# Mamba block with a per-channel FFN: A's rows loaded from GpSimd's queue, GpSimd's fills reordered, and tile 14's turn and the last G moved in the tail

## The chip, the cores and the metric

One Trainium2 chip, all 8 cores, each with its own part of the tokens and no exchange between them. The metric is the device time in microseconds of the slowest core. The kernel before took 760.48 us (median of 3 runs, 759.25 to 761.03).

## What is computed

`x` is (32 sequences, 512 tokens, 256 channels), f32. Two residual blocks follow each other:

```
u     = layernorm(x);  xn = layernorm(u) * ln_w + ln_b
dtr, B, C = split(xn @ w_xproj, 64, 64, 64)
delta = softplus(dtr @ w_dt + b_dt);   A = -exp(A_log)          # 256 x 64
h_t   = exp(delta_t * A) * h_(t-1) + (delta_t * xn_t) * B_t      # scan over 512 tokens
y_t   = sum over the 64 states of h_t * C_t
x1    = x + (y + u * Dp) @ w_out
s     = layernorm(x1) @ Win + bin                                # 64 values
g     = sum over 16 of relu(s * W1 + b1) * W2, + b2              # per s, 16 hidden units
out   = x1 + g @ Wout + bout
```

## The kernel before

**Tiles, chunks, units.** A core has 4 sequences of 512 tokens, cut into 16 tiles of 128 tokens; a tile is two chunks of 64 tokens. The scan runs with 128 rows (two halves of the states' index times the 64 states) and 128 channel columns. Each chunk is 8 units of 16 channels x 64 tokens: TensorE makes the exponents of a unit from `delta_rows` and `a_rows` (L574), ScalarE takes the exponential into `decay` (L782, a ring of 4), and VectorE scans the unit (L972, `tensor_tensor_scan`). Meanwhile TensorE makes the next chunk's scan inputs delta*x*B, 8 tokens at a time, from `b_rows` and `dx_rows` (L593), and ScalarE places them in `state` (L769); it also sums y of the chunk before (L632). delta, dx and B are split in three bf16 parts, written to DRAM and loaded again as rows (6 parts, three times over: 18 rows in each of 4 row groups), since the matmul wants them that way; A's rows are made in the same way, once.

**Steps.** `run_steps` goes through r = -3 to 17. In step r each engine works on several tiles in fixed slots 0 to 15 (two chunks of 8 units): the scan of tile r, the statistics and projection of tile r+3 (LEAD), softplus, delta and dx of tile r+2, mixing of tile r-1, and the feed-forward (`finish`, `feed_forward`) of tile r-2. Each engine's order is written out by hand; semaphores (`Signal`, `Step.of`) tie them together. In r = -3 to -1 there is no scan. The first chunk's inputs are made in slot 15 of r = -1, alternately placed by ScalarE (L769) and VectorE (L994).

**SyncE's queue at the start** (`first_steps`, L503 to L522) issues in this order: a write of A's parts, B of tile 0 written and loaded, delta of tile 0 written (L490), B of tile 1 written (L483), then a wait for two fills (`rows_zeroed`), `load_delta` half 0 (L464, 4 DMAs), `load_a` (L453, 4 DMAs of 144 KB), `load_b` (L476) and `load_dx` (L420) for the second chunk, `load_delta` half 1, the x of tile 3 (L496), and writes of dx, delta and B. The first chunk's dx rows are issued by ScalarE.

**GpSimd's order at the start** (`step`, L1158): in r = -3 it makes the root of x's variance (`root_of_x`, L1151 and L1155) and fills `dx_rows` with zeros; in r = -2 `root_of_x`, then fills `delta_rows` (L1145, the second `rows_zeroed`) and `c_cols` (L1179), and makes the diagonals of W2 (L1135, L1138); in r = -1 `root_of_x`, then the rest of delta (L372 to L377) and of dx (L383, L385) of tile 1. For tile 0 VectorE makes these (same helpers, L368 and L380).

**The first scans on VectorE**: in step 0, slot 0, the scan of unit 0 is followed by the statistics of tile 3's x (`stats_of_x`, L1058 to L1069), then the scan of unit 1.

**The tail.** In r = 16 there is no scan left. y of the last chunk is summed at once by `last_y_sum` (L607), in two parts of 128 matmuls, in slots 0 and 3; between them, in slot 2, y of the chunk before is turned (L619). Tile 14 is then the feed-forward's tile: its normalised x1 is turned in slot 4 (`TURN_X1`, L728), copied by ScalarE (L887), S is made in slot 5 (L733), the 8 hidden units by ScalarE in slots 5 to 8 (L902), G in slots 9 and 10 (L741), its bias (L891), F in slot 12 (L747), and the output is added by VectorE (L1103). Tile 15's steps are interleaved by `run_finish` with the table `LAST_TILE` and use `post_of` = the second bank of `input_ps` and `x1_of` = `x_in` in place of `post_ps` and `x1`. The statistics of x1 are made by `add_x` in three parts, in slots 13, 14 and 15 (`ADD_X`) of the step before; GpSimd raises the variance to the power -1/2 (L1166), and in the last two steps VectorE normalises (L342):

```python
MIX, ADD_X = (13, 14), (13, 14, 15)
LAST_Y_PARTS, LAST_Y_SUM = 2, (8, 11)
LAST_Y, LAST_MIX, LAST_TILE = 4, 6, {7: (0, 1), 8: (2, 3), 10: (4, 5)}
TURN_X1, COPY_X1, SUM_S, HIDDEN = 4, 4, 5, (5, 6, 7, 8)
SUM_G, BIAS_G, SUM_F, ADD_X1 = (9, 10), 10, 12, 11
```

The functions that the change touches follow with their lines.

Of the kernel before, what the change touches and what calls it, by code (L numbers as in the profile page):

```python
# [23 lines left out]
ACT = mybir.ActivationFunctionType  # L24
# [26 lines left out]
def build(nc, x, per_row, x_proj, dt_proj, out_proj, bout, out, NS, M, INNER):  # L51

    TOKENS, D = x.shape
    P = 128
# [44 lines left out]
    with ctx:  # L99
# [206 lines left out]
        def post_of(st, tile):  # L306

            return post_ps if st.r + tile < TILES - 1 else input_ps[:, 512:]

        def x1_of(st, tile):  # L310

            return x1 if st.r + tile < TILES - 1 else x_in

        def run_finish(finish, st, slot):

# [119 lines left out]
        def _(sp):  # L435
# [9 lines left out]
                    sp.dma_start(a_dram[:, 3 * h:3 * h + 3, :].rearrange("o a (p c) -> p (o a) c", c=P),  # L445
                                 a_parts[:, :, h, :]).then_inc(a_written.handle, 16)

            def load_a():

                sp.wait_ge(a_written.handle, 16 * H2)  # L450
                sp.wait_ge(a_rows_zeroed.handle, 1)
                for g in range(G):
                    sp.dma_start(a_rows[32 * g:32 * g + TERMS, :, :].rearrange("p q c -> p (q c)"),  # L453
                                 all_parts_thrice(a_dram[0, :, g * QD * P:(g + 1) * QD * P])
                                 ).then_inc(a_loaded.handle, 16)

            def load_delta(st, k, half):

                if not is_chunk(2 * st.r + k):
# [43 lines left out]
            def first_steps():  # L503

                next_x(Step(-3))
                write_a()
                write_b(Step(-2))
                next_x(Step(-2))
                load_b(Step(-1), 0)
                write_delta(Step(-2))  # L510
                write_b(Step(-1))
                sp.wait_ge(*Step(-1).of(delta_written, 1))
                sp.wait_ge(rows_zeroed.handle, 2)
                load_delta(Step(0), 0, 0)
                load_a()
                load_b(Step(-1), 1)
                load_dx(sp, Step(-1), 1)
                load_delta(Step(0), 0, 1)
                next_x(Step(-1))
                write_dx(sp, Step(-1))  # L520
                write_delta(Step(-1))
                write_b(Step(0))  # L522
# [36 lines left out]
        def _(pe):  # L559
# [147 lines left out]
            def finish(st, slot):  # L707
                r = st.r
                for h in range(H2):
                    if slot == mix_slot(st, h) and is_tile(r - 1):  # L710
                        pe.wait_ge(*st.of(z_made, -1))

                        if r < TILES:
                            pe.wait_ge(*st.of(out_made, -2))
                        else:
                            pe.wait_ge(*st.of(decay_made, -1))
                        last = mm(post_of(st, -1)[:, 0:D], z_t[:, h, :], wout_sb[:, h, :],
                                  start=(h == 0), stop=(h == H2 - 1))
                        if h == H2 - 1:
                            last.then_inc(mixed.handle, 1)  # L720
                if not is_tile(r - 2):
                    return
                post = post_of(st, -2)

                if slot == TURN_X1:
                    pe.wait_ge(*st.of(x1_normed, -2))
                    for h in range(H2):
                        last = pe.transpose(post[:, h * P:(h + 1) * P], x1_ln[:, h * P:(h + 1) * P], ident[:, :])  # L728
                    last.then_inc(x1_turned.handle, 1)
                if slot == SUM_S:  # L730
                    pe.wait_ge(*st.of(x1_copied, -2))
                    for h in range(H2):
                        last = mm(post[:, 0:P], win_sb[:, h, :], x1_t[:, h, :], start=(h == 0), stop=(h == H2 - 1))  # L733
                    last.then_inc(s_summed.handle, 1)
                if slot in SUM_G:
                    part = NK // len(SUM_G)
                    at = SUM_G.index(slot) * part
                    pe.wait_ge(*st.of(hidden_made, -2))
                    for n in range(at, at + part):
                        half = n % 2  # L740
                        last = mm(post[half * M:(half + 1) * M, 2 * P:3 * P], w2_diag[:, n, :], hidden[:, n, :],  # L741
                                  start=(n < 2), stop=(n >= NK - 2))
                    if slot == SUM_G[-1]:
                        last.then_inc(g_summed.handle, 1)
                if slot == SUM_F:
                    pe.wait_ge(*st.of(g_made, -2))
                    mm(post[:, 0:D], g_t[:, :], fout_sb[:, 0, :], start=True, stop=True).then_inc(f_summed.handle, 1)  # L747
# [4 lines left out]
        def _(act):  # L752
# [127 lines left out]
            def feed_forward(st, slot):  # L880

                if not is_tile(st.r - 2):
                    return
                post = post_of(st, -2)
                if slot == COPY_X1:
                    act.wait_ge(*st.of(x1_turned, -2))
                    act.activation(x1_t[:, :, :], post[:, 0:D].rearrange("p (h t) -> p h t", h=H2), ACT.Copy)\  # L887
                       .then_inc(x1_copied.handle, 1)
                if slot == BIAS_G:
                    act.wait_ge(*st.of(g_summed, -2))  # L890
                    act.activation(g_t[:, :], post[:, 2 * P:3 * P], ACT.Identity, bias=g_bias[:, 0:1])\  # L891
                       .then_inc(g_made.handle, 1)
                if slot not in HIDDEN:
                    return
                part = NK // len(HIDDEN)
                at = HIDDEN.index(slot) * part
                act.wait_ge(ffn_biased.handle, 1)
                act.wait_ge(a_written.handle, 16 * H2)
                act.wait_ge(*st.of(s_summed, -2))
                act.wait_ge(*st.of(g_summed, -3))  # L900
                for n in range(at, at + part):
                    act.activation(hidden[:, n, :], post[:, 0:P], ACT.Relu, bias=hidden_bias[:, n:n + 1],  # L902
                                   scale=by_pair[:, 0, n:n + 1]).then_inc(hidden_made.handle, 1)
# [4 lines left out]
        def _(dve):  # L908
# [180 lines left out]
            def finish(st, slot):  # L1089
                r = st.r  # L1090
                for part in range(3):
                    if slot == (ADD_X[part] if r < TILES else LAST_MIX) and is_tile(r - 1):
                        add_x(st, part)
                if not is_tile(r - 2):
                    return
# [12 lines left out]
        def _(pool):  # L1108
# [23 lines left out]
            def w2_diagonals():  # L1132
# [5 lines left out]
                    op = pool.tensor_scalar(w2_diag[:, n, :], last, by_pair[:, 2, n:n + 1], None, ALU.mult)  # L1138
                op.then_inc(ffn_ready.handle, 1)

            def zero(z, signal):

                z = z.bitcast(F32)
# [14 lines left out]
            def step(st):  # L1158
# [14 lines left out]
                if r == -LEAD:  # L1173
                    zero(dx_rows[:, :, :, :, :].rearrange("p k g q c -> p (k g q c)"), rows_zeroed)
                if r == -LEAD + 1:
                    zero(delta_rows[:, :, :, :, :].rearrange("p k g q t -> p (k g q t)"), rows_zeroed)
                    for k in range(2):
                        for at in range(0, TC, TC // 2):
                            last = pool.memset(c_cols[:, k, at:at + TC // 2, :], 0.0)  # L1179
# [86 lines left out]
```

## Time and profile before

| | |
|---|---|
| median of 3 runs | 760.48 us (759.25 to 761.03) |
| the profiled execution's own time | 759.93 us |
| its span, slowest core (core 1) | 758.1 us; cores 754.2 to 758.1 us |
| PE / DVE / ACT / POOL busy | 86% / 92% / 86% / 74% of the span |
| scans on DVE (L972) | 256, 615.8 us |
| DMA issues on SP's queue, first 60 us | x, B, delta, dx, A; 0.6 to 0.8 us for most |

PE is TensorE, DVE VectorE, ACT ScalarE, POOL GpSimd, SP SyncE; SPq is an instruction of SP's queue, a DMA issue here. Times are us from the span's start. In a timeline a line has start, busy time, engine, line of the kernel, operation, output and inputs, count, and in brackets the idle time of the engine ahead of it with what ended it. In the chain of waits a line has start, duration and what the chain ran through. The profile is that of core 1 where no other core is named.

### The profile page before, as it was taken

Reading aid. Unit: us, or ns where it says so; the run is one execution under the profiler, and the core shown is the slowest. Engines: PE = TensorE matmul, PEld = TensorE weight load, DVE = VectorE, ACT = ScalarE, POOL = GpSimd, SP = SyncE. Lnnn points to the kernel's source line nnn. Section 1 sums busy time; section 2 is a strip of 40 time slices with the busy share of each in tenths; the row PEclk is TensorE's granted clock in tenths of the full one; section 3 lists DMA queues with packets and bytes.
Section 4 is the critical chain, followed back from the end, with each engine's and each line's share of the span. In section 5 each row is a group of like instructions: output and inputs, shape, how many; then the busy total and the mean of one; then the engine's idle time right before and its main releaser. Section 6 shows DMA issues by size and latency. Waiting matters only on the chain.

```text
span 758.1 us, 16971 instructions; the slowest of 8 cores (754.2 to 758.1 us)
## 1 busy us (share of the span) xinstructions
PE 655.7 (86%) x6560; PEld 344.1 (45%) x6560; DVE 696.8 (92%) x599; ACT 654.4 (86%) x990; POOL 559.1 (74%) x306
## 2 busy tenths in 40 slices
PE   2455989899898999999899989989999999899895
PEld 2312445454454545444454545445454544444463
DVE  6459999999999999999999999999999999989981
ACT  3468998999999999999989999999999999798933
POOL 8719869797988889797988979798887959602100
PEclk9999999999999999999999999999999999999997
DMA  4332222222222222222222222222221222121000
GB/s 92 82 100 75 54 71 57 60 68 59 77 52 78 60 64 62 64 70 53 82 58 67 60 59 76 55 77 58 72 62 56 63 61 71 39 75 33 25 16 15
DMA packets 72146, 46.95 MB, mean 62 GB/s; under 512 B 56057, under 2 KB 62650, under 8 KB 71994
## 3 DMA queue, kind: packets, MB, share of 16 engines
q1 hardware_dynamic: 70718, 44.62, 21.3%
q10 hardware_dynamic: 1348, 1.25, 0.7%
q8 instruction: 52, 0.85, 0.5%
q14 instruction: 28, 0.23, 0.1%
HBM read 34.11 MB, written 11.73 MB: 60 GB/s over the span
## 4 chain that ended last, share of the span: by engine, by line
DVE 46%; issue 18%; POOL 16%; PE 9%; ACT 8%; SPq 2%; DMA 1%; ACTq 1%; DVEq 0%; POOLq 0%
DVE state L972 39%; POOL sp_t L372 4%; POOL delta_parts_sb L377 4%; POOL delta_parts_sb L375 4%; POOL state L1130 3%; PE y_ps L632 3%; ACT decay L782 3%; ACT hidden L902 2%; PE input_ps L593 2%; PE exponent_ps L574 1%; DMA x_in<-in_x 1%; POOL dx_rows L1145 1%; DVE sp_c L351 1%; SPq L464 1%; ACT delta_parts_sb L848 1%
## 5 line engine op out<-in xcount | busy, mean ns | idle before, releaser
L972 DVE TENSOR_TENSOR_SCAN state<-decay,state 128x1040 f32<-128x1040 f32 x256 | 615.8, 2431 | 11.2 <-ACT decay L782 7.7
L769 ACT ACTIVATE state<-input_ps 128x1024 f32<-128x1024 f32 x248 | 277.4, 1119 | 48.4 <-PE input_ps L593 45.0
L632 PE MATMUL y_ps<-state,c_cols 128*32 128x128 f32 x3968 | 280.9, 411 | 27.8 <-DVE y_tok L988 23.2
L782 ACT ACTIVATE decay<-exponent_ps 128x1024 f32<-128x1024 f32 x252 | 262.2, 1040 | 3.6 <-PE exponent_ps L574 3.2
L574 PE MATMUL exponent_ps<-delta_rows,a_rows 128*128 128x256 bf16 x1008 | 153.8, 275 | 32.9 <-ACT decay L782 32.0
L632 PEld LDWEIGHTS y_ps<-state,c_cols 128*32 128x32 f32 x3968 | 125.2, 119 | 112.0 <-issue 81.2
L593 PE MATMUL input_ps<-dx_rows,b_rows 128*128 128x512 bf16 x504 | 154.9, 390 | 6.7 <-DMA dx_rows<-dx_parts 3.5
L1130 POOL COPY state<-state 128x64 f32<-128x64 f32 x56 | 96.0, 1714 | 75.0 <-DVE state L972 75.0
L574 PEld LDWEIGHTS exponent_ps<-delta_rows,a_rows 128*128 128x128 bf16 x1008 | 87.0, 98 | 107.1 <-ACT decay L782 83.6
L593 PEld LDWEIGHTS input_ps<-dx_rows,b_rows 128*128 128x128 bf16 x504 | 28.9, 98 | 116.8 <-issue 87.2
L342 POOL TENSOR_SCALAR x_ln<-x,moments,rstd 128x256 f32<-128x256 f32 x14 | 67.4, 4814 | 1.5
L358 POOL TENSOR_TENSOR sp_c<-sp_c,sp_r 128x256 f32<-128x256 f32 x14 | 34.7, 2477 | 38.1 <-ACT sp_r L816 38.1
L902 ACT ACTIVATE hidden<-post_ps,hidden_bias,per_row_sb 128x128 f32<-128x128 f32 x120 | 50.2, 497 | 1.3 <-PE post_ps L733 0.9
L385 POOL TENSOR_TENSOR dx_parts_sb<-dx_tok,dx_parts_sb 128x256 bf16<-128x256 f32 x15 | 39.3, 2622 | 1.2
L377 POOL TENSOR_TENSOR delta_parts_sb<-sp_t,delta_parts_sb 128x256 bf16<-128x256 f32 x15 | 38.5, 2567 | 1.2
L372 POOL TENSOR_TENSOR sp_t<-sp_t,delta_parts_sb 128x256 f32<-128x256 f32 x15 | 34.7, 2316 | 5.7 <-ACT delta_parts_sb L848 5.7
L363 POOL TENSOR_TENSOR sp_t<-sp_t,sp_c 128x256 f32<-128x256 f32 x14 | 36.9, 2632 | 1.1
L365 POOL TENSOR_TENSOR sp_e<-sp_t,xn_t 128x256 f32<-128x256 f32 x14 | 36.9, 2632 | 1.1
L360 POOL TENSOR_TENSOR sp_c<-sp_ln,sp_c 128x256 f32<-128x256 f32 x14 | 36.9, 2632 | 1.1
L1151 POOL TENSOR_TENSOR rstd<-rstd,minus_half 128x2 f32<-128x2 f32 x16 | 21.2, 1326 | 21.4 <-DVE rstd L1069 21.4
L1155 POOL TENSOR_SCALAR root_diag<-ident,rstd 128x128 f32<-128x128 f32 x16 | 33.3, 2084 | 1.6
L375 POOL CAST delta_parts_sb<-sp_t 128x256 bf16<-128x256 f32 x15 | 32.4, 2158 | 1.0
(128 smaller groups left out, 566.5 us busy)
## 6 DMA issues: line engine op xcount, KB each, us to landing
b_rows<-b_parts SPq DMA_DIRECT2D x128, 72.0 KB
delta_rows<-delta_parts SPq DMA_DIRECT2D x256, 36.0 KB
dx_rows<-dx_parts SPq DMA_DIRECT2D x124, 72.0 KB
b_parts<-b_parts_sb SPq DMA_DIRECT2D x64, 48.0 KB, 2.0
delta_parts<-delta_parts_sb SPq DMA_DIRECT2D x32, 96.0 KB, 2.6
dx_parts<-dx_parts_sb SPq DMA_DIRECT2D x60, 48.0 KB, 2.0
x_in<-in_x SPq DMA_DIRECT2D x16, 128.0 KB, 2.3
x_res<-in_x SPq DMA_DIRECT2D x16, 128.0 KB, 2.4
```

Of the source, the lines that this page charges most:

```text
L342: eng.tensor_scalar(dst[:, :], src[:, :], moments[:, n, 0:1], rstd[:, n, 1:2], ALU.subtract, ALU.mult).then_inc(signal.handle, 1)
L372: eng.tensor_tensor(sp_t[:, :, :], sp_t[:, :, :], delta_parts[:, 0, :, :], ALU.subtract)\
L375: eng.tensor_copy(delta_parts[:, 1, :, :], sp_t[:, :, :]).then_inc(delta_rest.handle, 1)
L377: eng.tensor_tensor(delta_parts[:, 2, :, :], sp_t[:, :, :], delta_parts[:, 1, :, :], ALU.subtract)\
L574: last = mm(exponent_of(st, k, s)[:, (q % 4) * G * TC:(q % 4 + 1) * G * TC], a_rows[:, q, :], delta_rows[:, s // 4, :, q % (QD // 2), :], ...
L593: last = mm(filled[:, n * 512:(n + 1) * 512], b_rows[:, kn, q, :], dx_rows[:, kn, :, q, :], start=True, stop=True)
L632: last = mm(y_ps[32 * g:32 * g + 32, 0:P], c_cols[:, kp, t, :], state[:, kp, :, 1 + G * (2 * s + n) + g], start=(s == 0 and n == 0), stop= ...
L769: act.activation(state[:, (k + 1) % 2, :, 1 + 2 * G * s:1 + 2 * G * (s + 1)], filled[:, :].rearrange("p (t d) -> p d t", t=2 * G), ACT.Copy)\
L782: act.activation(decay[:, s % 4, :, 1:W], exponent_of(st, k, s)[:, :].rearrange("p (d t) -> p d t", t=TC), ACT.Exp).then_inc(decay_made.ha ...
L902: act.activation(hidden[:, n, :], post[:, 0:P], ACT.Relu, bias=hidden_bias[:, n:n + 1], scale=by_pair[:, 0, n:n + 1]).then_inc(hidden_made ...
L972: dve.tensor_tensor_scan(stretch, decay[:, s % 4, :, :].rearrange("p d t -> p (d t)"), stretch, 0.0, ALU.mult, ALU.add).then_inc(scanned.h ...
L1130: pool.tensor_copy(dst, state[:, k, ch, W - 1]).then_inc(carried.handle, 1)
```

## The change

- `load_a` leaves SyncE's queue and is issued by GpSimd in r = -2, behind `root_of_x`, with the same two waits and the same four DMAs.
- In r = -2 GpSimd then waits until all three parts of tile 0's delta are made (`delta_rest`), and only then fills `delta_rows`. The fill of `c_cols` and the diagonals of W2 move to r = -1, behind `root_of_x` of that step and ahead of the rest of tile 1's delta.
- Tile 14's x1 is turned in slot 2 of r = 16 (11 - 8 - 1 = 2), behind the turn of y and ahead of the second part of `last_y_sum`, where it was in slot 4. The third part of its `add_x` moves from slot 15 to slot 14 of r = 15, ahead of the last scan.
- Tile 15's G is summed in `y_ps` where it was in the second bank of `input_ps`, and each of its 8 pairs of matmuls waits for its own hidden unit, not for all eight.

```diff
+        def g_of(st, tile):
+            return post_ps[:, 2 * P:3 * P] if st.r + tile < TILES - 1 else y_ps[:, 0:P]
...
+        def add_slot(r, part):
+            return LAST_MIX if r == TILES else ADD_X[part] if r < TILES - 1 else ADD_X[0] + (part > 0)
...
                 load_delta(Step(0), 0, 0)
-                load_a()
                 load_b(Step(-1), 1)
...
-                if slot == TURN_X1:
+                if slot == (TURN_X1 if r != TILES else LAST_Y_SUM[1] - UNITS - 1):
                     pe.wait_ge(*st.of(x1_normed, -2))
...
-                    pe.wait_ge(*st.of(hidden_made, -2))
+                    if r <= TILES:
+                        pe.wait_ge(*st.of(hidden_made, -2))
                     for n in range(at, at + part):
                         half = n % 2
-                        last = mm(post[half * M:(half + 1) * M, 2 * P:3 * P], w2_diag[:, n, :], hidden[:, n, :],
+                        if r > TILES:
+                            pe.wait_ge(*st.of(hidden_made, -2, n + 1))
+                        last = mm(g_of(st, -2)[half * M:(half + 1) * M, :], w2_diag[:, n, :], hidden[:, n, :],
                                   start=(n < 2), stop=(n >= NK - 2))
...
-                    act.activation(g_t[:, :], post[:, 2 * P:3 * P], ACT.Identity, bias=g_bias[:, 0:1])\
+                    act.activation(g_t[:, :], g_of(st, -2), ACT.Identity, bias=g_bias[:, 0:1])\
...
-                    if slot == (ADD_X[part] if r < TILES else LAST_MIX) and is_tile(r - 1):
+                    if slot == (add_slot(r, part)) and is_tile(r - 1):
...
+            def load_a():
+                pool.wait_ge(a_written.handle, 16 * H2)
+                pool.wait_ge(a_rows_zeroed.handle, 1)
+                for g in range(G):
+                    pool.dma_start(a_rows[32 * g:32 * g + TERMS, :, :].rearrange("p q c -> p (q c)"),
+                                 all_parts_thrice(a_dram[0, :, g * QD * P:(g + 1) * QD * P])
+                                 ).then_inc(a_loaded.handle, 16)
...
                 if r == -LEAD + 1:
+                    load_a()
+                    pool.wait_ge(*st.of(delta_rest, OLD))
                     zero(delta_rows[:, :, :, :, :].rearrange("p k g q t -> p (k g q t)"), rows_zeroed)
+                if r == -LEAD + 2:
                     for k in range(2):
                         for at in range(0, TC, TC // 2):
                             last = pool.memset(c_cols[:, k, at:at + TC // 2, :], 0.0)
```

## Rows read from the trace of the kernel before

**Rows 1.** The page's first line: the span and the cores' spread.

```profile
span 758.1 us, 16971 instructions; the slowest of 8 cores (754.2 to 758.1 us)
```

**Rows 2.** The chain of waits, first 75 us: start, us, what it ran through.

```profile
28.62 0.75 SPq L464
...
31.77 0.73 SPq L453
...
34.80 0.76 SPq L476
...
44.00 8.86 DMA x_in<-in_x
```

**Rows 3.** Timeline of the first 75 us, VectorE.

```profile
19.72 1.08 DVE L383 CAST dx_parts_sb<-dx_tok 128x256 bf16<-128x256 f32 x1
...
21.62 1.10 DVE L375 CAST delta_parts_sb<-sp_t 128x256 bf16<-128x256 f32 x1
...
47.35 2.32 DVE L972 TENSOR_TENSOR_SCAN state<-decay,state 128x1040 f32<-128x1040 f32 x1 [0.83 <-ACT decay L782]
...
52.88 0.43 DVE L1058 BATCH_NORM_STATS2 stats<-x_in 128x6 f32<-128x256 f32 x1 [3.20 <-DMA x_in<-in_x]
...
54.08 2.31 DVE L972 TENSOR_TENSOR_SCAN state<-decay,state 128x1040 f32<-128x1040 f32 x1
```

**Rows 4.** Timeline of the first 75 us, TensorE's two waits for dx's rows.

```profile
37.38 1.03 PE L593 MATMUL exponent_ps<-dx_rows,b_rows 128*128 128x512 bf16 x2 [1.24 <-DMA dx_rows<-dx_parts]
...
51.49 1.01 PE L593 MATMUL input_ps<-dx_rows,b_rows 128*128 128x512 bf16 x2 [3.51 <-DMA dx_rows<-dx_parts]
```

**Rows 5.** Timeline of the last 42 us, all engines.

```profile
733.81 2.30 DVE L972 TENSOR_TENSOR_SCAN state<-decay,state 128x1040 f32<-128x1040 f32 x1
...
736.45 0.56 POOL L1166 TENSOR_TENSOR rstd<-rstd,minus_half 128x1 f32<-128x1 f32 x1 [19.62 <-DVE rstd L1086]
...
736.90 3.99 PE L607 MATMUL input_ps<-state,c_cols 128*32 128x64 f32 x128
737.04 0.42 DVE L342 TENSOR_SCALAR x_ln<-x,moments,rstd 128x256 f32<-128x256 f32 x1 [0.46 <-POOL rstd L1166]
...
740.82 0.44 PE L728 MATMUL post_ps<-ident,x_ln 128*128 128x128 f32 x2
...
741.28 0.33 PE L619 MATMUL tr_ps<-ident,y_tok 128*128 128x128 f32 x1
...
741.74 0.71 PE L733 MATMUL post_ps<-x_ln,out_proj_sb 128*128 128x128 f32 x4
...
751.77 1.98 PE L741 MATMUL input_ps<-hidden,w_diag 128*64 128x128 f32 x16 [2.28 <-ACT hidden L902]
```

**Rows 6.** The page's DMA issues: x, size, median us from issue to landing.

```profile
x_in<-in_x SPq DMA_DIRECT2D x16, 128.0 KB, 2.3
```

**Rows 7.** Timeline of the first 75 us, GpSimd.

```profile
17.03 3.62 POOL L1145 MEMSET delta_rows<- 128x1024 f32 x4
...
20.59 3.91 POOL L1179 MEMSET c_cols<- 128x1024 f32 x4
...
24.89 3.53 POOL L1138 TENSOR_SCALAR w_diag<-w_diag,per_row_sb 128x64 f32<-128x64 f32 x8
...
28.39 0.71 POOL L1151 TENSOR_TENSOR rstd<-rstd,minus_half 128x2 f32<-128x2 f32 x1
...
29.20 1.15 POOL L1155 TENSOR_SCALAR root_diag<-ident,rstd 128x128 f32<-128x128 f32 x1
...
31.83 0.67 POOL L372 TENSOR_TENSOR sp_t<-sp_t,delta_parts_sb 128x256 f32<-128x256 f32 x1 [1.49 <-ACT delta_parts_sb L848]
...
54.24 2.67 POOL L1151 TENSOR_TENSOR rstd<-rstd,minus_half 128x2 f32<-128x2 f32 x1 [18.98 <-DVE rstd L1069]
```

**Rows 8.** The spans of all cores: core 2.

```profile
core 2: 756.3 us, clock 0.985
```

**Rows 9.** Waits of VectorE from 40 to 70 us, core 2: total, times, longest.

```profile
DVE stats L1058 <- DMA x_in<-in_x: 0.6, 1, 0.6
```

More of the change, by code:

```diff
@@ L446, in write_a @@
                                  a_parts[:, :, h, :]).then_inc(a_written.handle, 16)
[L448 to L455, printed above, removed]
             def load_delta(st, k, half):
```

## The prediction

> **What bounds the kernel now.** The whole stands first: a span of 758.1 us on the slowest core, with cores from 754.2 us on [rows 1]. Sixteen tiles of scans on VectorE fill most of it, and the change touches none of them, so I read the two ends. At the start the chain of waits leads through SP's queue: the delta rows from 28.62, the four loads of A from 31.77, the B rows from 34.80, and at 44.00 the x of tile 3, whose landing ends the chain's longest piece, 8.86 us [rows 2]. On VectorE one sees what hangs on it: the first scan ends at 49.67 (47.35 + 2.32), then the statistics of that x wait 3.20 us, and the second scan starts at 54.08 only [rows 3]. TensorE waits in the same stretch for rows that SP issued behind A's: 3.51 us, to 51.49 [rows 4]. So DVE's stall at the start is a queue that is late; from 54.08 on the loop depends on its own steps, and I take it that a shift there is carried to the end. In the tail nothing is left to scan: the end is set by one chain of small operations, in which tile 15's G takes 1.98 us behind its last hidden unit [rows 5].
>
> **The loads of A.** SP loses four issues; from the first of A's to the first of B's they took 3.03 us (34.80 - 31.77) [rows 2]. All that SP issues behind them comes 3.0 us earlier: B's and dx's rows of the second chunk, delta's second half, x of tile 3 (44.00 to 41.0), then the writes of tile 1's dx and delta and of tile 2's B. The bytes move too: the four loads are 144 KB each and now start at about 18 us, not at 32. The 8.86 us of x's landing are mostly the backlog ahead of it, for the median of its 16 issues lands after 2.3 us [rows 6]. If A's transfers leave the backlog, x lands between 41.0 + 2.3 = 43.3 and 52.86 - 3.0 = 49.9; I take about 45.5. VectorE asks for it at 49.67, so the wait of 3.20 us is gone: **-3.2 us**, bounds -3.0 (x at 49.9) and -3.2. The dx rows for which TensorE waited 3.51 us shift alike; what is late next is the first scan itself and the 1.2 us of statistics behind it (52.88 to 54.08), and the second scan's row names no other wait.
>
> The Trainium skill (DMA: Bandwidth & Descriptors, Issuing engines are not separate DMA queues) says that DMAs issued from SP, ACT and GpSimd run on the same 16 engines and that a further issuer saves only issue time. By it alone x would land at 49.9, the term would be -3.0 and the sum below smaller by 0.2.
>
> **What it costs GpSimd.** No row shows a DMA issue on GpSimd. From below the nearest row is SP's 0.73 us, for four 2.9 us; from above I take the 3.03 us of a whole group of four for each single one, 12.1 us. GpSimd is free at 17.03 [rows 7], so the loads end between 20.0 and 29.2; I take 1 us each, 21, as the issue row is the nearest. Queued behind them and behind the new wait for tile 0's delta are the fill of `delta_rows` (3.62 us) and everything of r = -1; SP waits for the fill before its load at 28.62. Tile 0's delta is done by 23.2 at the latest (its last subtraction follows the cast at 21.62 + 1.10 by 0.42), so the fill ends at 26.8 at the latest where the loads end by 23.2: hidden ahead of 28.62 and of the root of tile 2 at 28.39. That root had waited for the diagonals (24.89 + 3.53 = 28.42) and can now come up to 0.6 us earlier.
>
> **The fills.** Two casts of tile 0 took 1.08 and 1.10 us with GpSimd's fills running beside them [rows 3, 7]; without these each may lose anything from 0 to its whole time. The first stands ahead of tile 0's dx write, so its bounds are those of the first scan's start; but the path from there to SP's load at 28.62 also runs over ScalarE's scaling of tile 1, which does not move: I take -0.2 us, near the lower end, between 0 and -1.1.
>
> `c_cols` and the diagonals (from 20.59 to 28.42, 7.8 us) now stand ahead of tile 1's rest of delta and dx: GpSimd ends its root at about 29.7, these at 37.5, and the rest, five operations of at most 0.67 us as the one at 31.83 is, some 3.4 us [rows 7], at 41.0. SP comes to the write of that dx at 41.5, ScalarE needs the delta parts made only at the end of r = -1, just ahead of the first scan: nothing, with 0.5 us of cover; were it gone, only writes of tile 1 would slip, which tile 1's loads need some 15 us later.
>
> **Tile 14's turn.** The third part of `add_x` now stands ahead of the last scan. That scan moves back by its two small operations, about 0.35 us (the 0.34 from the scan's end at 736.11 to GpSimd's start at 736.45), and ends at 736.5, and they are taken off behind it. GpSimd's power starts inside the scan. Rows show what that means: 0.56 us where it begins outside a scan (736.45) [rows 5], 2.67 us where it began 0.16 us into one (54.24 against 54.08), ending 0.5 us behind that scan [rows 3, 7]. So the power ends at about 737.0, as before, and the normalisation at 737.5, as before (737.46). TensorE now waits for it, and turns for 0.44 us, before part 2 of y: that starts at 737.9, not 736.90, **+1.0 us** (between +0.6, if the power is not held, and +1.0). S of tile 14 gets some back: it started 0.85 us behind the end of that part (741.74 - 740.89), waiting for turn and copy, and now follows y's turn, which started at 741.28, by about 0.2: 0.6 us behind. Net **+0.7 us**, between +0.3 and +1.0.
>
> **The last G.** Its 16 matmuls took 1.98 us behind the last hidden unit [rows 5]. Seven units' worth now lies beside ScalarE's hidden units. What is left is one pair: 0.25 us by its share, 0.9 by twice the 0.44 us of the two matmuls at 740.82; I take 0.5: **-1.5 us**, between -1.1 and -1.7. The reads by ScalarE and the sums lie in separate banks, so I add no collision.
>
> **The sum** on core 1: -3.2 - 0.2 + 0.7 - 1.5 = -4.2, span 753.9. But the slowest core counts. Core 2, at 756.3 [rows 8], waited only 0.6 us for x [rows 9], since its first scan was late by itself; it gains 0.6 + 0.2 + 0.8 = 1.6, to 754.7. That is the slowest then: 758.1 - 754.7 = 3.4 us less, 756.5 for the profiled execution of 759.93, which is 0.55 below the median of 760.48: **757.1 us** on the median's scale.
>
> **Rivals.**
> 1. *GpSimd's loads are slow: slower than before.* GpSimd then makes tile 2's root late, TensorE projects tile 2 ahead of the first inputs, and the first scan slips; SP too is held, at the fill. TensorE had 1.24 us to spare at 37.38 [rows 4], and 3.2 us of stall are there to be eaten: the start breaks even when the fill ends at 28.4 + 1.24 + 3.2 = 32.8, that is at 3.0 us for each load. At 4 us each it ends at 36.9: 4.1 us lost at the start, 0.8 won in the tail, 763.8 us. Against it: an issue is 0.7 us on SP. Chance 0.10.
> 2. *The slowest core is one without this stall.* As core 2's here, with a first scan that is late for another reason; cores also differ by up to 3.9 us at the end [rows 1], more than the start explains. Gain 0.6 to 1.6 us with a tail at 0 to -0.8: about 759.4. Chance 0.17.
> 3. *Only issue time is saved*, A's bytes delaying something else between 18 and 30 us, such as tile 0's dx write: the start gives 2 to 3.0 us, slowest core by core 2's count again near 755: 757.7. Chance 0.15. By the Trainium skill's rule on issuing engines, named above, this is what happens.
> 4. *The tail's turn costs its full 1.0 us and G gives 1.1*: tail 0, 757.9. Chance 0.08.
>
> The forecast itself has 0.50.
>
> **How the numbers follow.** Within 0.2% (1.5 us: 758.96 to 762.0) is what a measurement of this kernel can't tell from no change. Rival 1 lies above it, with 0.02 of rival 2; rival 2 lies mostly inside, 0.12 with 0.05 of the other cases; the rest is faster: 0.71, 0.17, 0.12. Low end: core 2's late scan was chance and core 1's bounds count, 3.2 + 1.1 + 0.6 (the root) at the start and 1.7 - 0.3 in the tail, 6.3 us, 754.2. High end 760.6: rival 2's smallest gain, 759.9, and some of the runs' own spread.
>
> **What would show it.** VectorE's wait for x ahead of L1058 gone, the second scan at about 50.6 us on core 1's like; SP's issue of x at 41; no TensorE wait for dx's rows at 51; the fill ending by 27; part 2 of y starting about 0.5 us behind the turn of y, with GpSimd's power at over 2 us; L741's last pair 0.5 us behind the last hidden unit. Wrong would be: GpSimd's root of tile 2 after 29, a first scan later than 47.4, or the same stall with another releaser.

## The result

The changed kernel takes 757.47 us (median of 20 runs, 756.16 to 759.99), the kernel before in runs beside it 759.64 us: a ratio of 0.9973, 95% interval 0.9965 to 0.9981, or 2.05 us faster with an interval of 1.4 to 2.7. The forecast was 757.1 us, 3.4 us faster. The time came out within 0.4 us of the forecast, but not by the forecast's sum, and in part by luck. The gain is six tenths of what was forecast, and the forecast time was counted from 760.48 us, 0.84 above what the kernel before takes in these runs. On the slowest core the start of the kernel gave less than a quarter of the 3.4 us expected from it, and the tail gave nearly twice its 0.8.

The profiled execution took 757.1 us, with a span of 755.3 us on core 4, now the slowest (the first line answers to [rows 1]):

```profile
span 755.3 us, 16971 instructions; the slowest of 8 cores (750.2 to 755.3 us)
```

**The start of the changed kernel.** GpSimd's timeline on that core, the counterpart of [rows 7]:

```profile
17.03 2.45 POOL L1147 DMA_DIRECT2D a_rows<-a_parts  x4
21.65 3.62 POOL L1155 MEMSET delta_rows<- 128x1024 f32 x4 [2.17 <-DVE delta_parts_sb L385]
27.09 0.83 POOL L1161 TENSOR_TENSOR rstd<-rstd,minus_half 128x2 f32<-128x2 f32 x1 [1.81 <-DVE rstd L1070]
29.12 3.61 POOL L1192 MEMSET c_cols<- 128x1024 f32 x4
```

The four loads cost GpSimd 2.45 us together, 0.6 each. The fill ends at 25.27, ahead of the 26.8 forecast as its latest, and SP is not held by it. SP does wait, for tile 0's delta write to land: 1.3 us on this core, 0.8 to 1.3 on all eight, where it had not waited before. VectorE's timeline, the counterpart of [rows 3]:

```profile
19.72 0.29 DVE L391 CAST dx_parts_sb<-dx_tok 128x256 bf16<-128x256 f32 x1
...
20.84 0.29 DVE L383 CAST delta_parts_sb<-sp_t 128x256 bf16<-128x256 f32 x1
...
49.92 2.32 DVE L973 TENSOR_TENSOR_SCAN state<-decay,state 128x1040 f32<-128x1040 f32 x1 [0.86 <-ACT decay L783]
...
53.34 2.31 DVE L973 TENSOR_TENSOR_SCAN state<-decay,state 128x1040 f32<-128x1040 f32 x1
```

The casts are short and the wait for x is gone: 3.42 us lie between the two scans, where there were 6.73. But the first scan starts at 49.92 where it started at 47.35. What it waited for stands in the chain of waits (start, us, what it ran through) and in TensorE's first inputs, the counterpart of the first line of [rows 4]:

```profile
22.61 5.97 DMA dx_parts<-dx_parts_sb
28.64 1.30 ACTq L428
...
31.52 8.47 DMA dx_rows<-dx_parts
```

```profile
40.03 1.03 PE L591 MATMUL exponent_ps<-dx_rows,b_rows 128*128 128x512 bf16 x2 [3.25 <-DMA dx_rows<-dx_parts]
```

The chain, which ran through SP's queue and x before [rows 2], now runs through tile 0's dx: its write to DRAM, then its load as rows. ScalarE issues that load only when the write has landed, at 28.64; in the eight cores' timelines of before it did so at 27.88 in the mean, now at 28.93. The times from issue to landing of this write, before and after (the view of DMA issues: count, KB each, median us), and of A's loads after:

```profile
dx_parts<-dx_parts_sb ACTq DMA_DIRECT2D x4, 48.0 KB, 2.4
```

```profile
a_rows<-a_parts POOLq DMA_DIRECT2D x4, 144.0 KB, 4.8
...
dx_parts<-dx_parts_sb ACTq DMA_DIRECT2D x4, 48.0 KB, 5.5
```

A's loads, issued at 17.0 to 19.5 us, move their 576 KB until 25.3 us (last packet, mean of the cores), and tile 0's dx write, issued at 20.5 to 23.2, takes 5.5 us instead of 2.4. Over all cores the write takes 2.1 to 2.4 us before and 5.0 to 6.1 now. The mean start of the second scan over the eight cores went from 53.87 to 52.59 us: 1.3 us gained, not 3.4.

**The tail of the changed kernel**, the counterpart of [rows 5]:

```profile
729.97 2.31 DVE L973 TENSOR_TENSOR_SCAN state<-decay,state 128x1040 f32<-128x1040 f32 x1
...
732.92 2.32 DVE L973 TENSOR_TENSOR_SCAN state<-decay,state 128x1040 f32<-128x1040 f32 x1
733.09 2.50 POOL L1176 TENSOR_TENSOR rstd<-rstd,minus_half 128x1 f32<-128x1 f32 x1 [17.54 <-DVE rstd L1087]
...
736.10 0.44 PE L726 MATMUL post_ps<-ident,x_ln 128*128 128x128 f32 x2 [0.29 <-DVE x_ln L350]
...
736.47 3.98 PE L605 MATMUL input_ps<-state,c_cols 128*32 128x64 f32 x128
...
741.80 2.90 ACT L903 ACTIVATE hidden<-post_ps,hidden_bias,per_row_sb 128x128 f32<-128x128 f32 x8 [4.84 <-PE post_ps L731]
...
748.09 2.90 ACT L903 ACTIVATE hidden<-input_ps,hidden_bias,per_row_sb 128x128 f32<-128x128 f32 x8 [1.45 <-PE input_ps L731]
...
748.70 2.77 PE L742 MATMUL y_ps<-hidden,w_diag 128*64 128x128 f32 x16
...
751.51 0.37 ACT L892 ACTIVATE g_t<-y_ps,g_bias 128x128 f32<-128x128 f32 x1 [0.52 <-PE y_ps L742]
...
751.93 0.70 PE L748 MATMUL input_ps<-out_proj_sb,g_t 128*128 128x256 f32 x2 [0.46 <-ACT g_t L892]
752.66 0.42 DVE L1104 TENSOR_TENSOR y_out<-input_ps,x_in 128x256 f32<-128x256 f32 x1 [3.44 <-PE input_ps L748]
```

The power on GpSimd lies inside the last scan and takes 2.50 us. G's matmuls run beside the hidden units (750.99 is the end of the last one) and end at 751.47, 0.48 behind it. F, two matmuls behind the bias, takes 0.70 us. The lines of the kernel before that these are compared with and that [rows 5] do not have (the scan before the last, the last hidden units, bias, F and output):

```profile
731.26 2.31 DVE L972 TENSOR_TENSOR_SCAN state<-decay,state 128x1040 f32<-128x1040 f32 x1
...
748.82 2.90 ACT L902 ACTIVATE hidden<-input_ps,hidden_bias,per_row_sb 128x128 f32<-128x128 f32 x8 [1.36 <-PE input_ps L733]
...
753.80 0.37 ACT L891 ACTIVATE g_t<-input_ps,g_bias 128x128 f32<-128x128 f32 x1 [2.08 <-PE input_ps L741]
...
754.22 1.22 PE L747 MATMUL input_ps<-out_proj_sb,g_t 128*128 128x256 f32 x2 [0.47 <-ACT g_t L891]
...
755.48 0.42 DVE L1103 TENSOR_TENSOR y_out<-input_ps,x_in 128x256 f32<-128x256 f32 x1 [5.52 <-PE input_ps L747]
```

From the end of the scan before the last to the end of the last addition are 20.80 us (732.28 to 753.08), where there were 22.33 (733.57 to 755.90). So of the 2.8 us between the two profiled spans, 0.74 come from the start (54.08 to 53.34), 1.53 from the tail, and 0.55 from the stretch between, where the eight cores of the kernel before alone differ by 3.5 us. These are two different cores; in the mean over all eight, start, tail and stretch between gave 1.3, 1.2 and 0.5 us.

### The profile page after: what moved, and what is told of

The parts are those of the page before. It is cut to its first block, busy times and chain, and to the rows that moved or that the text cites. A ratio compares the mean times of both kernels' runs of the same rounds, so it can differ in the third digit from the quotient of the medians.

```text
span 755.3 us, 16971 instructions; the slowest of 8 cores (750.2 to 755.3 us)
## 1 busy us (share of the span) xinstructions
PE 657.1 (87%) x6560; PEld 344.3 (46%) x6560; DVE 695.3 (92%) x599; ACT 653.9 (87%) x990; POOL 562.8 (75%) x310
## 4 chain that ended last, share of the span: by engine, by line
DVE 42%; issue 18%; POOL 16%; PE 10%; ACT 10%; DMA 2%; ACTq 1%; DVEq 0%; POOLq 0%
DVE state L973 35%; POOL sp_t L380 4%; POOL delta_parts_sb L385 4%; ACT decay L783 4%; PE y_ps L630 4%; POOL delta_parts_sb L383 4%; POOL state L1131 3%; ACT hidden L903 2%; PE input_ps L591 2%; PE exponent_ps L572 2%; ACT state L770 1%; DMA dx_rows<-dx_parts 1%; POOL dx_rows L1155 1%; DVE sp_c L359 1%; DMA dx_parts<-dx_parts_sb 1%
## 5 line engine op out<-in xcount | busy, mean ns | idle before, releaser
L770 ACT ACTIVATE state<-input_ps 128x1024 f32<-128x1024 f32 x248 | 277.3, 1118 | 43.7 <-PE input_ps L591 39.9
L630 PE MATMUL y_ps<-state,c_cols 128*32 128x128 f32 x3968 | 280.8, 411 | 26.4 <-DVE y_tok L989 23.3
L591 PE MATMUL input_ps<-dx_rows,b_rows 128*128 128x512 bf16 x504 | 155.0, 390 | 2.0 <-ACT state L770 1.5
L591 PEld LDWEIGHTS input_ps<-dx_rows,b_rows 128*128 128x128 bf16 x504 | 29.2, 98 | 111.9 <-issue 83.5
L385 POOL TENSOR_TENSOR delta_parts_sb<-sp_t,delta_parts_sb 128x256 bf16<-128x256 f32 x15 | 38.5, 2567 | 1.2
L371 POOL TENSOR_TENSOR sp_t<-sp_t,sp_c 128x256 f32<-128x256 f32 x14 | 36.9, 2637 | 1.1
L373 POOL TENSOR_TENSOR sp_e<-sp_t,xn_t 128x256 f32<-128x256 f32 x14 | 36.8, 2628 | 1.1
L368 POOL TENSOR_TENSOR sp_c<-sp_ln,sp_c 128x256 f32<-128x256 f32 x14 | 36.8, 2628 | 1.1
```

The lines of the kernel that those rows point to most:

```text
L385: eng.tensor_tensor(delta_parts[:, 2, :, :], sp_t[:, :, :], delta_parts[:, 1, :, :], ALU.subtract)\
L591: last = mm(filled[:, n * 512:(n + 1) * 512], b_rows[:, kn, q, :], dx_rows[:, kn, :, q, :], start=True, stop=True)
L630: last = mm(y_ps[32 * g:32 * g + 32, 0:P], c_cols[:, kp, t, :], state[:, kp, :, 1 + G * (2 * s + n) + g], start=(s == 0 and n == 0), stop= ...
L770: act.activation(state[:, (k + 1) % 2, :, 1 + 2 * G * s:1 + 2 * G * (s + 1)], filled[:, :].rearrange("p (t d) -> p d t", t=2 * G), ACT.Copy)\
```

## The experiments

Each is the changed kernel or the kernel before with the edit shown, in runs beside the kernel before (759.6 to 759.9 us). Two columns help to read them: the first inputs (TensorE's first L591 or L593) and the second scan, as means over the eight cores' timelines of the profiled run.

| kernel | A's loads | median us | ratio to before, 95% interval | first inputs | second scan |
|---|---|---|---|---|---|
| before | SP, behind delta | 759.64 | 1 | 37.2 | 53.9 |
| changed | GpSimd, 17.0 | 757.47 | 0.9973 (0.9965 to 0.9981) | 38.9 | 52.6 |
| e1_no_a | none | 754.69 | 0.9930 (0.9912 to 0.9947) | 35.9 | 49.5 |
| e2_fills_only | SP | 758.79 | 0.9993 (0.9983 to 1.0004) | 36.6 | 53.2 |
| e3_g_only | SP | 757.47 | 0.9975 (0.9965 to 0.9985) | 37.0 | 53.4 |
| e4_turn_only | SP | 760.13 | 1.0004 (0.9993 to 1.0014) | 36.8 | 53.4 |
| e5_a_late | GpSimd, 29.2 | 759.93 | 1.0002 (0.9993 to 1.0011) | 41.5 | 55.4 |
| e6_a_behind_dx | GpSimd, 26.4 | 758.81 | 0.9984 (0.9974 to 0.9994) | 39.5 | 53.6 |
| e7_queue_only | GpSimd, 17.0 | 762.11 | 1.0032 (1.0022 to 1.0043) | 43.7 | 57.9 |
| e8_a_behind_c | GpSimd, 32.7 | 754.68 | 0.9933 (0.9917 to 0.9949) | 36.0 | 50.4 |
| e9_no_turn | GpSimd, 17.0 | 757.37 | 0.9965 (0.9954 to 0.9975) | 38.5 | 52.7 |
| e10_late_no_turn | GpSimd, 32.7 | 755.41 | 0.9940 (0.9923 to 0.9957) | 36.3 | 50.7 |
| e11_fills_g | SP | 756.75 | 0.9960 (0.9946 to 0.9973) | 36.4 | 53.1 |
| e12_half_a | GpSimd, 17.0, half | 756.58 | 0.9966 (0.9954 to 0.9979) | 37.8 | 51.8 |

### The parts by themselves

**e1_no_a**: the changed kernel without A's loads (A's rows stay zero).

```diff
                 if r == -LEAD + 1:
-                    load_a()
                     pool.wait_ge(*st.of(delta_rest, OLD))
...
-                if r == 0:
-                    pe.wait_ge(a_loaded.handle, 16 * G)
```

> The changed kernel without any load of A: a_rows stays zero and TensorE does not wait for it, so the exponents are zero; all else is done. My theory: A's transfers between 19 and 26 us hold up the write of tile 0's dx and with it ScalarE's load of dx's rows, and this is what took back part of the gain. Then here the dx load is issued at 27.0 (28.6 in the changed kernel), the first scan starts at about 46.4 on most cores (48.8 median) and the second 3.4 us behind it, 49.8; a time some 2 us below the changed kernel's. Rival, B's rows: they come 3 us earlier and share the DMA engines with dx's rows; then the load is issued early too, but the first scan still starts at 48 or later and the time is within 0.5 us of the changed kernel.

Measured: 754.69 us, 2.8 below the changed kernel. In the chain of its slowest core the load of tile 0's dx is issued at 27.05 and its last part takes 5.70 us, not 8.47, and the dx write has left the chain; that write takes 3.5 us from issue to landing:

```profile
27.05 1.17 ACTq L428
...
29.73 5.70 DMA dx_rows<-dx_parts
```

```profile
dx_parts<-dx_parts_sb ACTq DMA_DIRECT2D x4, 48.0 KB, 3.5
```

Of the write's way from 2.4 to 5.5 us, A's loads make 2.0; the rest is there in e2 too (3.1 to 3.5 us by core), with the fills' new order and A's loads on SP. So the loads of A still cost 2.8 us in the place that the change gives them. The write is not all of it: in the mean over the cores the first inputs come 3.03 us later with A's loads than without, 1.86 by the later issue of the dx load (28.93 against 27.07) and 1.2 because that load itself takes longer, at a time when A's last packet is long past (25.3). What it meets there was not tried.

**e2_fills_only**, **e3_g_only** and **e4_turn_only**: the kernel before with one part of the change each, the fills (A's loads stay on SP), the last G in its own bank, and tile 14's turn with `add_slot`.

```diff
                 if r == -LEAD + 1:
+                    pool.wait_ge(*st.of(delta_rest, OLD))
                     zero(delta_rows[:, :, :, :, :].rearrange("p k g q t -> p (k g q t)"), rows_zeroed)
+                if r == -LEAD + 2:
                     for k in range(2):
```

> The kernel before with only GpSimd's fills reordered (they wait for tile 0's delta; c_cols and the diagonals in r = -1); A's loads stay on SP. My theory: two casts drop from 1.1 to 0.3 us, the dx load is issued at 27.0, the first scan starts at about 46.5 (before: 47.9 median), but x of tile 3 still lands behind A's rows, so VectorE's wait for x grows to about 4 us and the second scan gains only 0.7 us: 0.7 us faster, ratio 0.999. Rival, the reordered fills themselves make the start late: first scan at 48 or later, no gain or a loss.

> The kernel before with only the last G in its own bank, unit by unit. From the last hidden unit to the end of G 0.5 us (2.0 before on most cores), and TensorE's clock stays at 2.4 GHz for F, 0.7 us where it was 1.2: 2.0 us off the tail on cores whose G ran at 1.2 GHz, 1.5 on the others; ratio 0.9975. Rival, the clock of F depends on the turn of tile 14 or on chance, not on G's matmuls: F stays at 1.2 us and the gain is 1.5 at most.

> The kernel before with only tile 14's turn between the two parts of y and the third part of add_x ahead of the last scan. By the trace of the changed kernel: the last scan ends 0.4 us later, GpSimd's power takes 2.5 us (held by the scan), the hidden units of tile 14 start 6.56 us behind that scan (6.52 before): 0.45 us slower at the end, ratio 1.0005, not to be told from no change in the time, but in the trace. Rival, the change meant a gain: hidden units of tile 14 at 6.0 us or less behind the last scan.

Measured: the fills 0.07% faster and the turn 0.04% slower, each with an interval that holds no change; G alone 0.25% faster, 757.47 us, as much as the whole change. In e2 the first inputs come 0.5 us earlier than before, the casts take 0.29 us, and on its slowest core VectorE waits for x 2.74 us still. In the turn's kernel power and part 2 of y stand as in the changed one; the last scan starts 0.4 us later behind the one before it, and the output ends 0.2 us later behind the last scan (mean over the cores, 19.84 against 19.64): 0.6 us in all.

**e7_queue_only**: the changed kernel with GpSimd's fills in the old order, behind A's loads.

```diff
                     load_a()
-                    pool.wait_ge(*st.of(delta_rest, OLD))
                     zero(delta_rows[:, :, :, :, :].rearrange("p k g q t -> p (k g q t)"), rows_zeroed)
-                if r == -LEAD + 2:
                     for k in range(2):
```

> The changed kernel (tail included) with GpSimd's fills in their old order behind A's loads: no wait for tile 0's delta, c_cols and the diagonals in r = -2. The casts take 1.1 us again, the dx write starts 0.8 us later and is held up by A's transfers as well, and tile 2's root waits for the diagonals until about 31: the first scan starts at about 50, the second at 53.5: 1 us slower than the changed kernel, ratio 0.9985. Rival: the fills' order is worth nothing: same as the changed kernel.

Measured: 762.11 us, slower than before and 4.6 above the changed kernel, where 1 was expected: the cast did not take 1.1 us. GpSimd and VectorE on its slowest core:

```profile
19.46 3.67 POOL L1155 MEMSET delta_rows<- 128x1024 f32 x4
...
23.02 3.68 POOL L1190 MEMSET c_cols<- 128x1024 f32 x4
```

```profile
19.73 7.12 DVE L391 CAST dx_parts_sb<-dx_tok 128x256 bf16<-128x256 f32 x1
```

Pushed back by the 2.45 us of A's loads, the eight fills run from 19.46 to 26.70, and the cast of tile 0's dx, begun at 19.73, ends with them; on all eight cores it took 7.11 or 7.12 us. In the kernel before it took 1.08 [rows 3], with the fills begun at 17.03 [rows 7]. The Trainium skill (SBUF — State Buffer, Who interferes with whom) has a cast that runs in a two-port mode and a GpSimd instruction contend for a pair of ports that the first of them takes for its whole instruction. The trace agrees that the cast stands still, but here it stood through eight fills in a row, not through one.

### Where A's loads may go

**e5_a_late** issues them behind the root of r = -1, **e6_a_behind_dx** behind the fill and a wait for tile 0's dx write, **e8_a_behind_c** behind the third fill. Each also drops `load_a()` from its place in r = -2, which the lines below do not show.

```diff
                 if r == -LEAD + 2:
+                    load_a()
                     for k in range(2):
```

```diff
                     zero(delta_rows[:, :, :, :, :].rearrange("p k g q t -> p (k g q t)"), rows_zeroed)
+                    pool.wait_ge(*st.of(dx_written, OLD))
+                    load_a()
```

```diff
                     last.then_inc(c_zeroed.handle, 1)
+                    load_a()
                     w2_diagonals()
```

> The changed kernel with A's four loads issued by GpSimd in r = -1, behind tile 2's root (at about 29 us), not at 17. My theory: tile 0's dx write is no longer held up, ScalarE's dx load is issued at 27.0, and the first scan starts at about 46.5 to 47 with the second 3.4 us behind: 1.5 to 2 us faster than the changed kernel, ratio to the kernel before 0.995. Rival: A's bytes, wherever they go, cost the DMA engines their time; here they meet dx's rows themselves between 31 and 37 us, the first scan starts at 48.5 or later and the time is the changed kernel's or worse.

> The changed kernel with A's loads issued by GpSimd in r = -2 behind the fill of delta_rows and a wait until tile 0's dx is written (at about 25.5 us). My theory: dx load issued at 27.0, tile 2's root about 1 us later than in the changed kernel, first scan at 46.5 to 47.5, second 3.4 behind: 1.5 us faster than the changed kernel, ratio 0.9955. Rival: A's bytes meet dx's rows, first scan at 48.5 or later.

> The changed kernel with GpSimd's four loads of A moved from 17.0 us to behind the third fill (c_cols), where GpSimd comes free at 32.7 us. Theory (A's bytes cost time where they meet tile 0's dx, its write near 22 to 26 us or its load near 28 to 36 us): here the write lands near 25.5, ScalarE issues the load at 26.95 as in the kernel without A, A's packets begin only near 33.5, so tile 0's rows land within 1.5 us of the 34.8 of the kernel without A; the first scan starts near 46.5 and the second near 50 (changed kernel: mean 49.2 and 52.6), and the time is 754.7 to 756.0. Rival 1 (A's rows cost their 2 to 3 us wherever they go, as in the three places tried so far): second scan at 52 or later, 757.3 or more. Rival 2 (A lands behind the first scan's need near 44 us): TensorE waits for a_rows before the first exponent, 757 or more.

Measured: 759.93, 758.81 and 754.68 us. In the first two the theory failed and the rival held, with a first scan at 52.0 and 50.2 us in the mean: the dx write is quick again (ScalarE issues the load at 27.4 us), but now A's packets, at 30.8 to 42.3 and 27.9 to 35.1 us, run beside the load itself. The chain's piece for its last part, in e5, e6 and e8:

```profile
30.89 11.60 DMA dx_rows<-dx_parts
```

```profile
30.07 9.79 DMA dx_rows<-dx_parts
```

```profile
29.69 7.00 DMA dx_rows<-dx_parts
```

In e8, with A's loads issued at 32.68, the write is over and the load nearly so (its last packet comes at 35.5 us in the mean) when A's first packet comes, at 34.0. Its slowest core:

```profile
32.68 2.44 POOL L1147 DMA_DIRECT2D a_rows<-a_parts  x4
...
36.74 1.04 PE L591 MATMUL exponent_ps<-dx_rows,b_rows 128*128 128x512 bf16 x2 [1.78 <-DMA dx_rows<-dx_parts]
...
47.49 2.32 DVE L973 TENSOR_TENSOR_SCAN state<-decay,state 128x1040 f32<-128x1040 f32 x1 [0.97 <-ACT decay L783]
...
50.90 2.31 DVE L973 TENSOR_TENSOR_SCAN state<-decay,state 128x1040 f32<-128x1040 f32 x1
```

On this core there is no wait for A (on three others TensorE waits 0.4 to 0.7 us for it; A's last packet comes at 44.5 us in the mean), and the time is that of the kernel without A's loads, though the second scan comes 0.85 us later than there. At 754.68 us, 0.9933 of before, this version is faster than both kernels; its interval ends below the changed kernel's.

**e12_half_a**: the changed kernel with two of the four loads left out.

```diff
-                    pe.wait_ge(a_loaded.handle, 16 * G)
+                    pe.wait_ge(a_loaded.handle, 16 * 2)
...
-                for g in range(G):
+                for g in range(2):
                     pool.dma_start(a_rows[32 * g:32 * g + TERMS, :, :].rearrange("p q c -> p (q c)"),
```

> The changed kernel with two of A's four loads left out (the rows of two groups of A stay zero, so half of the decay exponents are zero); everything else, the fills and their waits too, as in the changed kernel. Theory (the delay comes with A's packets, which share the transfer engines with tile 0's dx write): half the packets, about half the delay; tile 0's dx write lands between the 25.3 without A and the 27.7 of the changed kernel, the second scan starts at 50.3 to 52, and the time is 755.2 to 756.6, between 754.7 without A and 757.5. Rival (the delay comes with GpSimd's queue being in use at all, however little it carries): 757 or more. Rival 2 (it begins only beyond some amount of data): 755 or less.

Measured: 756.58 us, at the upper end. On its slowest core the dx write took 4.2 us (5.5 with all four, 3.5 with none), and the second scan came at 51.8 in the mean, between 49.5 and 52.6. The delay grows with what is moved: by core the write takes 3.0 to 3.5 us with none of the loads, 3.7 to 4.2 with two and 5.0 to 6.1 with all four. Half the bytes kept 1.9 of the 2.8 us, but with intervals of about a microsecond on each of these times that can't be told from half, and the time alone doesn't rule out the rival at 757 us either.

### What the queue and the turn are worth

**e9_no_turn** is the changed kernel with tile 14's turn as before, **e10_late_no_turn** the same with e8's place for A, **e11_fills_g** the changed kernel without the turn and with A's loads on SP, as they were. The edit of e9:

```diff
-                if slot == (TURN_X1 if r != TILES else LAST_Y_SUM[1] - UNITS - 1):
+                if slot == TURN_X1:
...
-                    if slot == (add_slot(r, part)) and is_tile(r - 1):
+                    if slot == (ADD_X[part] if r < TILES else LAST_MIX) and is_tile(r - 1):
```

> The changed kernel with tile 14's turn and the order of the residual sums put back as they were; loads of A, fills and the last G stay changed. Theory (the turn costs about half a microsecond at the end and buys nothing): 0.3 to 0.6 us below the changed kernel, 756.9 to 757.2; part 2 of the last y starts 0.8 us behind the last scan's end instead of 1.23, and the power on GpSimd takes 0.56 us instead of 2.50. Rival (the turn gives the last G its place, and without it the eight units of G are late): 757.5 to 758.5.

> The two edits together: A's loads behind the third fill, and tile 14's turn as it was before. Theory (the two act at opposite ends of the kernel and add up): 754.3 to 755.6, below both kernels. Rival (A's place makes no difference): 757.0 or more.

> The kernel before with the fills' new order and the last G in its own bank; A's loads stay on SP and tile 14's turn stays as it was. It is the changed kernel less the queue and less the turn. Theory (on GpSimd at 17 us A's loads take the wait for x away and give most of it back by delaying tile 0's dx): the second scan starts near 53.3, 0.6 later than the mean 52.66 of the changed kernel without the turn, and the time is 757.0 to 758.2, within half a microsecond of the changed kernel and 2 to 3 above the kernel with A's loads behind the third fill. Rival (the queue is worth the 3.4 us predicted for the head): 759.5 or more.

Measured: 757.37, 755.41 and 756.75 us. Without the turn the output ends 17.58 us behind the last scan (mean over the cores) instead of 18.00, and the last scan follows the one before it 0.24 us behind its end instead of 0.64, 0.8 us in all; but the times of e9 and of the changed kernel, and of e10 and e8, can't be told apart. e11 decides on the queue: with A's loads back on SP, the time is no higher than with them on GpSimd (756.75 against 757.37, intervals that overlap). The wait for x is there again, 3.30 us on its slowest core,

```profile
45.62 2.33 DVE L979 TENSOR_TENSOR_SCAN state<-decay,state 128x1040 f32<-128x1040 f32 x1 [0.83 <-ACT decay L789]
...
51.24 0.43 DVE L1065 BATCH_NORM_STATS2 stats<-x_in 128x6 f32<-128x256 f32 x1 [3.30 <-DMA x_in<-in_x]
...
52.44 2.31 DVE L979 TENSOR_TENSOR_SCAN state<-decay,state 128x1040 f32<-128x1040 f32 x1
```

and the first scan starts at 47.2 in the mean, 2.0 us earlier than in e9, the second 0.4 later. Moving A's loads to GpSimd at 17 us traded one wait for another.

## Why the prediction came out as it did

**The loads of A (-3.2): the step that failed, though the forecast time came near.** Its first half held: SP issued x at 41.33 (forecast 41.0), x was there when VectorE asked, the wait was gone on all eight cores, and GpSimd's issues were cheaper than the 1 us taken. What failed is the sentence that what is late next is "the first scan itself and the 1.2 us of statistics": the first scan was carried over at its old time although the text had just moved 576 KB into the stretch where its inputs are written and loaded. It slipped from 48.06 to 49.17 us in the mean. With both casts 0.8 us shorter it should have come earlier; against e1 the slip is 3.05 us, of which 1.86 are the later issue of the dx load. Rival 3 had named the place, tile 0's dx write, but priced the start at 2 to 3.0 us; the trade took nearly all: e9's second scan comes 0.4 us ahead of e11's, which has the same fills and A's loads on SP. The rule of the Trainium skill that stood there (DMA: Bandwidth & Descriptors, Issuing engines are not separate DMA queues) agrees with the write's 5.5 us against the 3.5 without A; used on x alone, as the text did, it had given a loss of only 0.2. That A's bytes cause the slip is shown by e1 (no bytes, no slip), e12 (half the bytes, a write between the two), and e5, e6 and e8 (the slip follows the place of the bytes); why the load behind the write takes 1.2 us longer as well stays open.

**The fills (-0.2).** The casts fell to 0.29 us, and e2 puts their worth at 0.07%, 0.5 us, with an interval that holds both no change and the 0.2 forecast. Not seen was that the new order is what makes A's loads on GpSimd bearable at all: in the old order they push the fills onto the cast (e7, 4.6 us).

**Tile 14's turn (+0.7).** Its steps came as forecast. Counted from the end of the scan before the last, the last scan starts 0.40 us later (0.35 forecast), the power takes 2.50 us inside it, part 2 of y starts 0.86 later (1.0), and the hidden units of tile 14, at 742.62 in the kernel before, 0.47 later (0.7, with 0.3 regained at S; it regained 0.39). The hidden units of tile 15, whose chain ends the kernel, start 0.56 later. In the mean over the cores the turn makes the tail 0.6 us longer in e4 and 0.8 in the changed kernel against e9, so the term was about right. It buys nothing that these runs show.

**The last G (-1.5).** From the end of the last hidden unit to the end of G are 0.48 us where there were 2.03: -1.55, and e3 alone gives 0.25%, 1.9 us. A second gain was not in the sum: from the start of the bias to the end of the output are 1.57 us where there were 2.10. F's two matmuls took 0.70 us, not 1.22, because the granted clock was 1.00 (2.4 GHz) and not 0.50 (1.2 GHz). The views by windows, G and F of before, then F of after (us, busy time of each engine, clock, DMA share, GB/s):

```profile
751.70:753.75 2.05, 1.98 (x16) 1.57 (x16) 0.00 (x0) 0.02 (x1) 0.00 (x0) 0.50 0.00 0
754.20:755.45 1.25, 1.22 (x2) 0.50 (x2) 0.00 (x0) 0.00 (x0) 0.00 (x0) 0.50 0.00 0
```

```profile
751.90:752.65 0.75, 0.70 (x2) 0.30 (x2) 0.00 (x0) 0.00 (x0) 0.00 (x0) 1.00 0.00 0
```

Before, TensorE had stood idle for 2.28 us ahead of G [rows 5]; now it works through the hidden units beside ScalarE. e3, with nothing but G's edit, shows F at 0.70 us too, on all eight cores; in the kernel before F took 1.22 on all eight. In the changed kernel it is 0.70 on six cores, and 1.12 and 1.04 on cores 3 and 7, whose G ended 0.75 us behind its last hidden unit at a granted clock of 0.50. Among the kernels with the new G such cores, whose F took longer than 0.70, stand only in those with tile 14's turn: 13 of 56, and none of 32 in e3, e9, e10 and e11. So G's matmuls ahead of F are not the whole cause; that they raised the clock is read from these windows and was not tried by itself.

**The slowest core.** The sum passed from core 1 to core 2, whose first scan was late by itself, and so lowered 4.2 to 3.4. What it read there as one core's affair is the rule in the changed kernel: the first scan starts at 46.97 to 50.70 us by core, and on the slowest, core 4, at 49.92. One sum among the rivals is off by a little: at 4 us for each load the fill would end at 36.65 us (17.03 + 16 + 3.62), not 36.9, and nothing hangs on it.

## What to carry to other kernels

A transfer that is moved to an idle queue takes its bytes along: before the wait that it leaves is booked as a gain, ask which write or load in the new stretch stands on the path to the first work, and price it by what that transfer takes with and without company. Look for a place where the moved bytes meet nothing that ends a wait; here the same four loads cost 2.8 us at 17 us and nothing that the time shows at 33 us. At the end of a kernel, feed a sum piece by piece as its inputs come: here it hid all but 0.5 us of the sum, and on most cores the matmuls behind it ran at a granted clock of 1.00.

## What was not expected of the hardware

- A cast on VectorE begun 0.27 us after the first of eight back-to-back fills on GpSimd lasted 7.11 us, to the end of the last; in the kernel before, begun at the end of the third of eight, it had lasted 1.08 us. What lets it through in one case and not in the other stays open.
- Four DMAs issued by GpSimd took 2.45 us in all (0.6 each), less than SP's 3.03.
- The dx write that started earlier, since the casts were shorter, landed no earlier even without A: its last packet at 25.7 us in e1 against 25.2 before (means over the cores). What it meets there was not tried.
